# Low parts of feed-forward weights made by accumulating DMAs, gate multipliers applied at the split of the gated product

## What was changed

The negated high part is now written by ACT into the low part's tensor, by a second copy with scale -1.0, and a DMA issued by POOL adds the weight from DRAM to it (`accum_op=ALU.add`): four DMAs for w1 (units 0-3, 4-7, 8-11, 12-16) and two for w2 (units 0-7, 8-16). The 51 POOL instructions of the split are gone, the multiplication of w2 with them; the multipliers are applied when the gated product is split, as a per-partition scale of ACT's copy and as the scalar of the DVE's instruction, which becomes a scalar_tensor_tensor. The waits that protect the shared tensors go by the negated copies and no longer by the finished low parts. Six semaphores of the gate arithmetic on the DVE are merged into one, with the same waits.

```diff
-            def w1lo_stage(u):
-                pool.wait_ge(S["w1hi_ready"], min(u // 4, 3) + 1)
-                pool.tensor_tensor(w1lo[:, u, :], w1_sb[:, u, :], w1hi[:, u, :].bitcast(F32), ALU.subtract).then_inc(S["w1lo_ready"], 1)
...
-            for u in range(U):
-                pool.tensor_tensor(w2_sb[:, u, :], w2_sb[:, u, :], mult_sb[:, u:u + 1].broadcast_to([P, D]), ALU.mult)\
-                    .then_inc(S["w2m_ready"], 1)
-            for u in range(6):
-                w1lo_stage(u)
+            def w1lo_add(k):
+                u0, u1 = W1G[k]
+                pool.wait_ge(S["w1neg_ready"], k + 1)
+                pool.dma_start(w1lo[:, u0:u1, :], w1T[:, u0:u1, :], accum_op=ALU.add).then_inc(S[f"w1lo{k}"], 16)
...
+            w1lo_add(0)
+            w1lo_add(1)
             for t in (0, 1, 4, 5):
...
-            for u in range(6, U):
-                w1lo_stage(u)
-            pool.wait_ge(S["w1lo_ready"], U)
+            w1lo_add(2)
+            w1lo_add(3)
+            w2lo_add(0)
+            w2lo_add(1)
             pool.memset(on[:], 0.0).then_inc(S["c_on0"], 1)
-            for u in range(U):
-                w2lo_stage(u)
...
-                dve.tensor_tensor(alo[:, n % R, :], a[:, n % 2, :], ahi[:, n % R, :].bitcast(F32), sub_)\
-                    .then_inc(S["alo_ready"], 1)
+                dve.scalar_tensor_tensor(out=alo[:, n % R, :], in0=a[:, n % 2, :], scalar=mult_sb[:, n % U:n % U + 1],
+                                         in1=ahi[:, n % R, :].bitcast(F32), op0=mul_, op1=sub_).then_inc(S["alo_ready"], 1)
...
-            for k in range(3):
-                A(w1hi[:, 4 * k:4 * k + 4, :], w1_sb[:, 4 * k:4 * k + 4, :], ACT.Copy).then_inc(S["w1hi_ready"], 1)
...
-                A(w2hi[:, u0:u1, :], w2_sb[:, u0:u1, :], ACT.Copy).then_inc(S["w2hi_ready"], 1)
+            for k, (u0, u1) in enumerate(W1G):
+                act.wait_ge(S["ld_w1a" if u1 <= WA else "ld_w1b"], 16)
+                A(w1hi[:, u0:u1, :], w1_sb[:, u0:u1, :], ACT.Copy)
+                A(w1lo[:, u0:u1, :], w1_sb[:, u0:u1, :], ACT.Copy, scale=-1.0).then_inc(S["w1neg_ready"], 1)
+            act.wait_ge(S["ld_w2"], 16)
+            for u0, u1 in W2G:
+                A(w2hi[:, u0:u1, :], w2_sb[:, u0:u1, :], ACT.Copy)
+                A(w2lo[:, u0:u1, :], w2_sb[:, u0:u1, :], ACT.Copy, scale=-1.0).then_inc(S["w2neg_ready"], 1)
...
-                A(ahi[:, n % R, :], a[:, n % 2, :], ACT.Copy).then_inc(S["ahi_ready"], 1)
+                A(ahi[:, n % R, :], a[:, n % 2, :], ACT.Copy, scale=mult_sb[:, n % U:n % U + 1]).then_inc(S["ahi_ready"], 1)
```

More of the change, by code:

```diff
@@ L190, in build @@
                  "num_mm den_ready rden_ready o_ready oT_mm oT_ready wo_mm xb_ready y_ready st_done mv_ready lnv_done "
-                 "rstd_ready x1_ready x1b_ready vx_mm vx_ready va_ready mean_mm mean_ready mvbc_ready cb_mm cb_ready "
+                 "rstd_ready x1_ready x1b_ready vx_mm vx_ready va_ready mean_mm mvbc_ready cb_mm cb_ready "
                  "kst_mm kst_full kst_his ks_ready qst_mm qst_full qst_his qs_ready x1T_mm x1T_ready "
@@ L194, in build, with group_of @@
                  "on_ready wox_mm y2_ready st2_done mv2_ready lnv2_done rstd2_ready x2_ready x2T_mm x2hi_ready x2lo_ready "
[L195 to L198, removed]
+                 "g_hi g_lo lg_mm lg_ready top_ready vals_ready rep_ready dl_ready el_ready gate_sums "
+                 "comb_ready cT_mm cT_ready comb_stored0 comb_stored1 "
+                 "w1neg_ready w2neg_ready w1lo0 w1lo1 w1lo2 w1lo3 w2lo0 w2lo1 g_mm h_mm gelu_done gc_ready a_ready ahi_ready alo_ready fc2_mm "
+                 "yt_mm st3_done mv3_ready lnv3_done rstd3_ready res_ready stored").split()
         S = {n: sem(n) for n in names}
         slot_filled = [[sem(f"slot_filled{s}{j}") for j in range(UPL)] for s in range(B)]
+        W1G = ((0, 4), (4, 8), (8, WA), (WA, U))
+        W2G = ((0, 8), (8, U))
+        def group_of(groups, u):
+            return next(k for k, (u0, u1) in enumerate(groups) if u0 <= u < u1)
         block = ctx.enter_context(nc.Block())
@@ L614, in fc1 @@
                 if s == 0:
-                    pe.wait_ge(S["w1lo_ready"], u + 1)
+                    pe.wait_ge(S[f"w1lo{group_of(W1G, u)}"], 16)
                 for part, (c, signal) in enumerate(((slice(P, 2 * P), "g_mm"), (slice(0, P), "h_mm"))):
@@ L628, in fc2 @@
                 if s == 0:
-                    pe.wait_ge(S["w2lo_ready"], u + 1)
+                    pe.wait_ge(S[f"w2lo{group_of(W2G, u)}"], 16)
                 pe.wait_ge(S["alo_ready"], n + 1)
@@ L739, in _, with w2lo_add @@
                         .then_inc(S["va_ready"], 1)
-            def w1lo_stage(u):
-                pool.wait_ge(S["w1hi_ready"], min(u // 4, 3) + 1)
-                pool.tensor_tensor(w1lo[:, u, :], w1_sb[:, u, :], w1hi[:, u, :].bitcast(F32), ALU.subtract).then_inc(S["w1lo_ready"], 1)
[L746 to L752, removed]
-            for u in range(U):
-                pool.tensor_tensor(w2_sb[:, u, :], w2_sb[:, u, :], mult_sb[:, u:u + 1].broadcast_to([P, D]), ALU.mult)\
-                    .then_inc(S["w2m_ready"], 1)
-            for u in range(6):
-                w1lo_stage(u)
+            def w1lo_add(k):
+                u0, u1 = W1G[k]
+                pool.wait_ge(S["w1neg_ready"], k + 1)
+                pool.dma_start(w1lo[:, u0:u1, :], w1T[:, u0:u1, :], accum_op=ALU.add).then_inc(S[f"w1lo{k}"], 16)
+            def w2lo_add(k):
+                u0, u1 = W2G[k]
+                pool.wait_ge(S["w2neg_ready"], k + 1)
+                pool.dma_start(w2lo[:, u0:u1, :], w2T[:, u0:u1, :], accum_op=ALU.add).then_inc(S[f"w2lo{k}"], 16)
+            w1lo_add(0)
+            w1lo_add(1)
             for t in (0, 1, 4, 5):
@@ L958, in gates @@
                 dve.wait_ge(S["rep_ready"], TPB * (b + 1))
-                dve.tensor_tensor(sel[:, T, :], rep[:, T, 0:E], lg[:, T, 0:E], ALU.not_equal).then_inc(S["sel_ready"], 1)
+                dve.tensor_tensor(sel[:, T, :], rep[:, T, 0:E], lg[:, T, 0:E], ALU.not_equal).then_inc(S["gate_sums"], 1)
                 dve.wait_ge(S["el_ready"], b + 1)
[L961 to L971, removed]
+                dve.wait_ge(S["gate_sums"], 6 * b + 1)
+                dve.tensor_tensor(em[:, T, :], el[:, T, :], sel[:, T, :], mul_).then_inc(S["gate_sums"], 1)
+                dve.tensor_reduce(zs[:, T], el[:, T, :], AX.X, add_).then_inc(S["gate_sums"], 1)
+                dve.wait_ge(S["gate_sums"], 6 * b + 2)
+                dve.tensor_reduce(s3[:, T], em[:, T, :], AX.X, add_).then_inc(S["gate_sums"], 1)
+                dve.wait_ge(S["gate_sums"], 6 * b + 4)
+                dve.scalar_tensor_tensor(out=dn[:, T], in0=zs[:, T], scalar=1e-20, in1=s3[:, T], op0=mul_, op1=add_)                    .then_inc(S["gate_sums"], 1)
+                dve.wait_ge(S["gate_sums"], 6 * b + 5)
+                dve.reciprocal(rd[:, T], dn[:, T]).then_inc(S["gate_sums"], 1)
+                dve.wait_ge(S["gate_sums"], 6 * b + 6)
                 dve.wait_ge(S["c_comb0"], 1)
@@ L1023, in act_product @@
                 if n == 0:
-                    dve.wait_ge(S["w2lo_ready"], U)
+                    dve.wait_ge(S["w2neg_ready"], len(W2G))
                 if n >= 2:
@@ L1139, in o_copy @@
                 act.wait_ge(S["pv_mm"], 4 * b + 2 * hf + 2)
-                act.wait_ge(S["w1lo_ready"], U)
+                act.wait_ge(S["w1neg_ready"], len(W1G))
                 A(oraw[:, b, 2 * hf:2 * hf + 2, :], bank[4 + hf][:, 0:2 * NS].rearrange("p (u n) -> p u n", u=2), ACT.Copy)                    .then_inc(S["oraw_ready"], 1)
@@ L1172, in den_inverse @@
                         .then_inc(S["rdx_ready"], 1)
-            act.wait_ge(S["ld_w1a"], 16)
-            for k in range(3):
-                A(w1hi[:, 4 * k:4 * k + 4, :], w1_sb[:, 4 * k:4 * k + 4, :], ACT.Copy).then_inc(S["w1hi_ready"], 1)
[L1177 to L1180, removed]
-                A(w2hi[:, u0:u1, :], w2_sb[:, u0:u1, :], ACT.Copy).then_inc(S["w2hi_ready"], 1)
+            for k, (u0, u1) in enumerate(W1G):
[6 more added lines that the diff above has]
+                A(w2lo[:, u0:u1, :], w2_sb[:, u0:u1, :], ACT.Copy, scale=-1.0).then_inc(S["w2neg_ready"], 1)
             for n in range(16):
```

## What the kernel has to compute

```python
x = layernorm(x + linear_attention(x))
x = layernorm(x + cross_attention(x, ctx))
h = einsum('td,efd->etf', xt, fc1_w) + fc1_b[:, None, :]
xh, g = h[..., :F], h[..., F:]
a = gelu(g) * xh * geglu_mult[:, None, :]
yexp = einsum('etf,edf->etd', a, fc2_w) + fc2_b[:, None, :]
y = einsum('etd,te->td', yexp, comb)      # comb: top 3 of 15
...                                       # the shared expert, with s_geglu_mult
x = layernorm(x + y + ys)
```

## The kernel as it stood

| | value |
|---|---|
| median time | 178.0 us |
| the profiled execution's own span | 175.9 us |
| PE busy | 153.6 us (87%) |
| DVE busy | 118.5 us (67%) |
| ACT busy | 90.0 us (51%) |
| POOL busy | 84.3 us (48%) |
| low part of the gated product, L1034, on DVE | 34 times, mean 1147 ns, 39.0 us |
| gated product, L1029, on DVE | 34 times, mean 750 ns, 25.5 us |
| high part of the gated product, on ACT | 34 times, mean 630 ns, 21.4 us |
| routing weight times gelu, L779, on POOL | 30 times, mean 1338 ns, 40.1 us |
| w1 low parts, L744, on POOL | 17 times, mean 723 ns, 11.7 us |
| w2 times the multipliers, L754, on POOL | 17 times, mean 454 ns, 7.1 us |

### Its profile

The page is one execution under the profiler, slowest core; times in us unless marked ns, Lnnn a source line. Parts: engine busy times, 40 slices in busy tenths (PEclk is TensorE's granted clock), DMA queues, the critical chain, the costliest instruction groups (busy, mean ns, idle before and its releaser), DMA issues.

```text
span 175.9 us, 2648 instructions
## 1 busy us (share of the span) xinstructions
PE 153.6 (87%) x867; PEld 107.7 (61%) x867; DVE 118.5 (67%) x285; ACT 90.0 (51%) x183; POOL 84.3 (48%) x128
## 2 busy tenths in 40 slices
PE   7998956877938999999998889999999999999750
PEld 2776943534525568685875666777687877777330
DVE  0385599995696210705457996999764799998973
ACT  2355735951320245246398765666456556665731
POOL 8508719949999400000025507555504765555400
PEclk9999999855555555569999999999999999999997
DMA  5689255000000000003302422431070233431022
GB/s 151 171 230 348 74 237 156 0 0 0 4 0 0 0 4 0 0 11 128 113 15 61 156 70 60 132 112 54 28 221 26 95 141 118 123 124 34 2 60 60
DMA packets 9433, 14.59 MB, mean 83 GB/s; under 512 B 1566, under 2 KB 4398, under 8 KB 9164
## 3 DMA queue, kind: packets, MB, share of 16 engines
q1 hardware_dynamic: 9132, 13.90, 25.3%
q10 hardware_dynamic: 288, 0.52, 1.0%
HBM read 13.84 MB, written 0.59 MB: 82 GB/s over the span
## 4 chain that ended last, share of the span: by engine, by line
PE 63%; DVE 16%; issue 11%; POOL 5%; DMA 2%; ACT 2%; DVEq 0%; POOLq 0%
PE bank L621 6%; PE bank L623 6%; PE bank L622 6%; PE bank L632 5%; POOL ek L779 5%; PE bank L634 3%; PE bank L633 3%; PE bank L516 3%; PE bank L490 3%; DVE xb L845 2%; PE bank L322 2%; PE bank L315 2%; PE bank L503 2%; PE bank L474 2%; DMA pT<-comb_d 2%
## 5 line engine op out<-in xcount | busy, mean ns | idle before, releaser
L779 POOL TENSOR_TENSOR ek<-ek,pT 128x512 f32<-128x512 f32 x30 | 40.1, 1338 | 66.1 <-ACT ek L1066 66.1
L1034 DVE TENSOR_TENSOR alo<-late,stacks 128x512 fp32r<-128x512 f32 x34 | 39.0, 1147 | 0.8 <-ACT stacks L1066 0.7
L1029 DVE SCALAR_TENSOR_TENSOR late<-bank,b_sb,ek 128x512 f32<-128x512 f32 x34 | 25.5, 750 | 12.3 <-POOL ek L779 5.8
L1066 ACT ACTIVATE ek<-bank,b_sb 128x512 f32<-128x512 f32 x34 | 23.3, 685 | 13.5 <-PE bank L623 13.5
L1066 ACT ACTIVATE stacks<-late 128x512 fp32r<-128x512 f32 x34 | 21.4, 630 | 15.1 <-DVE late L1029 15.0
L621 PE MATMUL bank<-x2hi,w1hi 128*128 128x512 f32 x68 | 27.7, 407 | 1.4 <-DVE late L1029 1.4
L623 PE MATMUL bank<-x2hi,w1lo 128*128 128x512 f32 x68 | 26.8, 395 | 0.0
L622 PE MATMUL bank<-x2lo,w1hi 128*128 128x512 f32 x68 | 26.7, 393 | 0.0
L1066 ACT ACTIVATE pT<-bank 128x308 f32<-128x308 f32 (+1 forms) x32 | 7.4, 302 | 20.6 <-PE bank L503 20.6
L632 PE MATMUL bank<-stacks,w2hi 128*128 128x512 f32 x34 | 15.1, 444 | 2.6 <-DVE alo L1034 2.5
L621 PEld LDWEIGHTS bank<-x2hi,w1hi 128*128 128x128 f32 x68 | 12.8, 188 | 6.8 <-DVE late L1029 2.7
(11 more groups left out here) (182 smaller groups left out, 276.7 us busy)
## 6 DMA issues: line engine op xcount, KB each, us to landing
pT<-comb_d SPq DMA_DIRECT2D x30, 256.0 KB, 3.3
early<-w1T_d SPq DMA_DIRECT2D x1, 1536.0 KB, 6.2
late<-w2T_d SPq DMA_DIRECT2D x1, 1088.0 KB, 4.9
early<-w1T_d SPq DMA_DIRECT2D x1, 640.0 KB, 5.4
early<-xT_d ACTq DMA_DIRECT2D x2, 256.0 KB, 4.5
x_sb<-x_d SPq DMA_DIRECT2D x1, 512.0 KB, 8.6
out_d<-y SPq DMA_DIRECT2D x4, 128.0 KB, 1.8
wA_sb<-wA_d SPq DMA_DIRECT2D x1, 256.0 KB, 4.0
```

The costliest lines, as they stand in the source:

```text
L779: pool.tensor_tensor(gl[:, n % 2, :], gl[:, n % 2, :], comb_bc[:, s, e % UPL, :], ALU.mult).then_inc(S["gc_ready"], 1)
L1029: dve.scalar_tensor_tensor(out=a[:, n % 2, :], in0=bank[2 + n % 2][:], scalar=b1_sb[:, u, 0:1], in1=gl[:, n % 2, :], op0=add_, op1=mul_).t ...
L1034: dve.tensor_tensor(alo[:, n % R, :], a[:, n % 2, :], ahi[:, n % R, :].bitcast(F32), sub_)\
L1066: return nc.scalar.activation(out, in_, f, **kw)
```

## On the chip

Faster: a run takes 3.6% less time than it did.

The changed kernel took 171.94 us (median of four runs, 171.81 to 176.33), beside 178.66 us for the kernel before (177.92 to 180.28). The ratio is 0.964, with a 95% interval of 0.957 to 0.971: faster by 3.6%. The ratio leaves out the run of 176.33 us, an execution in the slower state with a lower granted clock (0.856 beside 0.891). Six later runs of the same file, unedited, gave 171.8 once and 175.1 to 175.6 five times. The median of all ten runs of the changed kernel is 175.2 us, beside 178.1 us for 43 later runs of the kernel before, which is 2.9 us or 1.6%. So the size of the gain has to be read together with the clock that each run was granted.

What follows compares the result with a forecast made beforehand. During the weight split, a chain alternating between PE and DVE at half PE clock was taken as the bound. Minus 3.2, plus 0.4, 0 and plus 0.2 gave minus 2.6 us, 175.4; the clock made it 174.9 us, range 171.5 to 179.3.

Steps and rivals of the forecast that it cites:

- The applies: Second norm, during the weight split: the DVE's four apply instructions fall from 4.38 to about 1.15 us, minus 3.2 us.
- The doubled weight copies on ScalarE: Weight split: ACT's copies grow to 12.8 us, the first exponential starts some 0.7 us later, partly absorbed: plus 0.4 us.
- The DMAs: Six adding DMAs run where DMA engines were idle, done before the feed-forward part needs each group: 0 us.
- The feed-forward loop: Low part's new form costs about the same, ACT's scaled copy adds a little latency near the end: plus 0.2 us.
- The feared case: Feed-forward loop: DVE's new form takes 0.2 us more per item and becomes the limit, about 180.5 us; slower: 0.16.
- The clock: Closing the PE's gap might bring the full clock back a little earlier than 84 us: half a microsecond gained.

## Review

### Why the prediction was right

The main cause of the measured gain is contention between GpSimd and the VectorE that the change ends. Before, GpSimd subtracted the weights' low parts while the VectorE applied the second norm, and four applies took 4.4 us; after, the DMAs make the low parts, GpSimd is idle there, and the four take 1.0 us. When eight useless subtractions were put back on GpSimd beside the applies, the applies took 5.4 us and the kernel 177.7 us, beside 178.2 us before and 171.9 to 175.3 us (medians of two sets of runs) for the changed kernel.

The predicted time, 174.9 us, lay 3.0 us above the 171.94 us first measured and 0.3 us from the median of all ten runs of the changed kernel (175.2 us). The range of 171.5 to 179.3 us held both. That it lies near the median of all ten is in part luck: the runs form two groups, three of the first four and one of the six later ones at about 172 us, the others at 175.1 to 176.3 us.

- **The applies: minus 3.2 us predicted.** Right: from 4.38 to 1.02 us on the chain, minus 3.36 us. When the VectorE was given 3.3 us of other work ahead of the applies, with GpSimd idle, the kernel took 177.7 us, as with the contention. So what counts is that the VectorE is late: TensorE waits for its maxima, 3.2 us before the change and 0.6 us after it.
- **The doubled weight copies on ScalarE: plus 0.4 us predicted.** They took 12.0 us, from 31.5 to 43.6 us, and held the first exponential at 43.55 us although its inputs were ready about 1.3 us earlier; 0.83 us of lead was lost there. What was missed is on the other side: the VectorE's small instructions at 30 to 36 us were also slowed by GpSimd (1.46 us for two that now take 0.40), and that put the kernel 1.3 us ahead in the first place. Together the two are minus 0.5 us by 47.3 us.
- **The DMAs: nothing predicted.** Right. The six DMAs moved 3.34 MB at up to 211 GB/s in a stretch where the DMA engines had been idle; no engine waited for them. Issuing them held GpSimd 0.81 to 1.47 us each.
- **The feed-forward loop: plus 0.2 us predicted.** The sign was right and it was 0.4 to 0.5 us: from the first matmul of the loop to the end, the two traces of the changed kernel took 93.2 us and the kernel before 92.8. With the multipliers alone moved to the split, and GpSimd still subtracting, it was 93.3 us and the kernel took 177.89 us, no gain. The scaled copy went from 630 to 722 ns and the low part from 1147 to 1178 ns. From 140.9 us on the chain now runs through the VectorE's two instructions per item; before, it ran through TensorE until 162.1 us. That shows how little slack the loop had. The feared case, in which the VectorE's new form takes 0.2 us more per item and limits the loop, did not come: it was 0.03 us.
- **The clock: minus 0.5 us predicted.** This is the mis-sized term. It was reckoned from a return of the full clock at 84 us, but before the change the trace has it at 77.9 us. In the profiled run of the changed kernel it came back at 65.0 us, 12.9 us earlier, fell at 68.4 and returned at 71.8, and the loop began 5.95 us earlier though the VectorE was only 3.8 us ahead at 57 us: 2.15 us came from the clock. It is not constant: 4 of 10 runs had a mean clock of 0.891 and took 171.8 to 172.1 us, the others not (175.1 to 176.3 us).
- **What is left without that return.** In the other trace of the changed kernel (175.11 us) the clock returned at 75.9 us, 1.9 us earlier than before, while the kernel was 3.75 us ahead at 57 us. At the start of the loop it was 2.9 us ahead and at the end 2.5 us (a span of 173.4 instead of 175.9 us). The loss of 0.9 us fits an estimate from these times: the lead of 3.75 us less the 1.9 us is some 1.8 us, in which work ran at half speed that had run at full speed before, and that costs half of them. The 2.5 us are very close to the 2.6 us that the prediction had summed up without the clock. The sum counted neither the gain at 30 to 36 us nor this loss.

Seven useless matmuls in TensorE's gap of the kernel before brought 174.0 to 175.2 us in four of ten runs, at a clock of 0.885 to 0.893 that none of 43 runs without them had. That shows that an occupied TensorE makes a shorter stretch at half clock possible with the path unchanged. It does not show what decides it in one execution. In the changed kernel with 3.3 us of other VectorE work, one run in four had a clock of 0.883 with TensorE's gap open. With seven matmuls in that gap, three of ten had 0.874 to 0.877, and in the one of them that was traced the clock was at full speed only from 50.1 to 53.5 us and then at half until 77.4 us. With the eight subtractions put back, the clock of the traced run was back at 69.8 us although TensorE's gap was 4.6 us long. What brings the early return stays open. The Trainium skill, "TensorE: Matmul & The Clock Gate", section on what is actually happening, says that activity releases the throttle and that the same kernel varies from run to run. The traces agree on the variation: the measured spread of the return for one file is 65.0 to 75.9 us. On the release they agree only in part. The clock rose during seven matmuls put into a gap, but in the kernel before TensorE was busy 26.6 of the 27 us from 53 to 80 us and the clock stayed at half until 77.9 us.

On contention the Trainium skill, "GPSIMD Engine Reference", section Specifications, says that GpSimd shares its SBUF interfaces with the VectorE and contends with two kinds of VectorE instruction: those in a two-port mode and those with two SBUF inputs. The traces fit: beside GpSimd's subtractions the applies (one SBUF input, 325 to 328 ns alone) went to a median of 1840 ns, and a small subtraction with two SBUF inputs from 0.18 to 0.65 us, while the statistics of the same norm took 0.85 us for four, and a maximum read from PSUM 0.46 us, in both kernels. No run here shows in which mode the applies work.

### What to carry to other kernels

A short VectorE instruction that takes several times what its twin elsewhere takes should be looked up in GpSimd's timeline: the cost is not in GpSimd's busy time but in whoever waits for the VectorE next. Work that only makes constants can be given to DMAs that add, if the DMA engines are idle there and ScalarE has room for the copies. Where a long stretch runs at half clock, time a change in many runs, because here one set of four runs told of 6.7 us where all ten told of 2.9 us. An equal mean clock is not enough: look in a trace for where the clock rose and fell.

### What the runs showed of the hardware that was not expected

- A VectorE apply of 128x128 beside a row of 128x256 GpSimd subtractions (723 ns each) lasted up to 2137 ns, and 4218 ns in the run with eight subtractions in a row. Alone it takes 326 ns, so by these lengths it waited for more than the one GpSimd instruction under way.
- One unedited kernel fell in two groups, 171.8 to 172.1 us and 175.1 to 176.3 us, while its two traces agree to 0.06 us from 30 to 65 us. TensorE ran the same matmuls at the same times in both; at 65.0 us the clock rose in one and stayed at half in the other until 75.9 us.
- TensorE can be busy for long at half clock: 26.6 of the 27 us from 53 to 80 us in the kernel before, with the full clock only from 77.9 us.
- DMAs that add into SBUF took 6.1 us for 512 KB (median of three) and 12.3 us for the last of 576 KB, issued behind the others, with the DMA engines' busy share at 0.84 to 1.06.
